# Causal attention on one core: the diagonal mask product opens the accumulation, and score products cover only the columns within reach

### Which function is being tuned?

```python
q = rope(heads(x @ W_q.T + b_q))
k = rope(heads(x @ W_k.T + b_k))
v = heads(x @ W_v.T + b_v)
scores = jnp.einsum('bhtd,bhsd->bhts', q, k)
causal = jnp.tril(jnp.ones((t, t), dtype=bool))
mask = jnp.where(causal, 0.0, -jnp.inf)
probs = jax.nn.softmax((scores + mask) / jnp.sqrt(jnp.float32(dh)), axis=-1)
out = jnp.einsum('bhts,bhsd->bhtd', probs, v)
out = out.transpose(0, 2, 1, 3).reshape(b, t, d)
return out @ W_o.T + b_o
...
x = _layernorm(x + attention(x))
x = _layernorm(x + experts(x))
```

### What was edited?

In both places the mask products are issued first, with `start=True`, and the score products after them, with `start=False` on the diagonal. The score product of strip `lane` is cut: in a max task to the keys up to the strip's last query, in a transposed score to the queries from the strip's first key on. Outside the diagonal nothing changes.

```diff
-                for lane in range(P // STRIP):
-                    own = slice(lane * STRIP, (lane + 1) * STRIP)
-                    last = M.matmul(dst[own, 0:w], QA[0:SPAN, h, bb * P + lane * STRIP:bb * P + (lane + 1) * STRIP], KA[0:SPAN, h, c * QT:c * QT + w],
-                                    start=True, stop=True, skip_group_check=True)
                 if diag:
                     for lane in range(P // STRIP):
                         own = slice(lane * STRIP, (lane + 1) * STRIP)
-                        last = M.matmul(dst[own, w - P + lane * STRIP:w], identb[:, own], mask_qk[:, lane * STRIP:P], start=False, stop=True, skip_group_check=True)
+                        last = M.matmul(dst[own, w - P + lane * STRIP:w], identb[:, own], mask_qk[:, lane * STRIP:P], start=True, stop=True, skip_group_check=True)
+                for lane in range(P // STRIP):
+                    own = slice(lane * STRIP, (lane + 1) * STRIP)
+                    wide = w - P + (lane + 1) * STRIP if diag else w
+                    last = M.matmul(dst[own, 0:wide], QA[0:SPAN, h, bb * P + lane * STRIP:bb * P + (lane + 1) * STRIP], KA[0:SPAN, h, c * QT:c * QT + wide],
+                                    start=not diag, stop=True, skip_group_check=True)
                 last.then_inc(max_ready, 1)
...
+                diag = kb >= i * BPT
+                if diag:
+                    for lane in range(P // STRIP):
+                        own = slice(lane * STRIP, (lane + 1) * STRIP)
+                        last = M.matmul(dst[own, q0:q0 + (lane + 1) * STRIP], identb[:, own], mask_kq[:, 0:(lane + 1) * STRIP], start=True, stop=True,
+                                        skip_group_check=True)
                 for lane in range(P // STRIP):
                     own = slice(lane * STRIP, (lane + 1) * STRIP)
-                    last = M.matmul(dst[own, q0:QT], KA[0:ROWS, h, kb * P + lane * STRIP:kb * P + (lane + 1) * STRIP], QA[0:ROWS, h, q0:QT],
-                                    start=True, stop=True, skip_group_check=True)
-                if kb >= i * BPT:
-                    for lane in range(P // STRIP):
-                        own = slice(lane * STRIP, (lane + 1) * STRIP)
-                        last = M.matmul(dst[own, q0:q0 + (lane + 1) * STRIP], identb[:, own], mask_kq[:, 0:(lane + 1) * STRIP], start=False, stop=True,
-                                        skip_group_check=True)
+                    first = q0 + lane * STRIP if diag else q0
+                    last = M.matmul(dst[own, first:QT], KA[0:ROWS, h, kb * P + lane * STRIP:kb * P + (lane + 1) * STRIP], QA[0:ROWS, h, first:QT],
+                                    start=not diag, stop=True, skip_group_check=True)
                 last.then_inc(st_ready, 1)
```

### What did one profiled run look like?

How to read it: one execution, slowest core, us unless ns; L and a number is a source line. 1 busy time by engine, 2 the same in 40 slices (tenths; PEclk the granted TensorE clock), 3 DMA queues, 4 the chain that set the end, 5 groups by cost and what they waited for, 6 DMA issues and landing times. The chain is left out here.

```text
span 634.0 us, 25423 instructions
## 1 busy us (share of the span) xinstructions
PE 555.2 (88%) x10686; PEld 384.2 (61%) x10686; DVE 482.0 (76%) x1121; ACT 388.9 (61%) x854; POOL 162.9 (26%) x251
## 2 busy tenths in 40 slices
PE   5788888999899999989999998889998989789930
PEld 2346535666457766557777466358474578789930
DVE  6878779898999999988989989989940056745525
ACT  2225336766667766767778776668789955444414
POOL 5716006000062010071000010240000024855545
PEclk9859889999999999999999999999999999999975
DMA  6532102201102101011010100010000011322142
GB/s 166 161 103 85 49 21 79 74 22 39 55 29 65 56 3 56 2 47 47 12 48 15 45 3 3 3 37 4 2 4 21 2 31 47 93 78 67 55 131 88
DMA packets 35260, 30.92 MB, mean 49 GB/s; under 512 B 4370, under 2 KB 32988, under 8 KB 35148
## 3 DMA queue, kind: packets, MB, share of 16 engines
q1 hardware_dynamic: 30336, 22.86, 12.6%
q0 software_dynamic: 2272, 4.72, 2.3%
q10 hardware_dynamic: 2540, 1.72, 0.9%
HBM read 12.80 MB, written 6.85 MB: 31 GB/s over the span
## 5 line engine op out<-in xcount | busy, mean ns | idle before, releaser
L813 ACT ACTIVATE probs<-scoresT 128x512 f32<-128x512 f32 (+3 forms) x640 | 306.4, 532 | 122.5 <-PE scoresT L1300 59.3
L943 DVE TENSOR_REDUCE mpart<-bank 128x1 f32<-128x512 f32 (+3 forms) x432 | 247.8, 602 | 26.1 <-PE bank L1230 12.7
L1295 PE MATMUL scoresT<-QA,KA 110*32 110x512 bf16 (+3 forms) x2560 | 248.6, 351 | 2.6 <-ACT probs L813 2.3
L1225 PE MATMUL bank<-KA,QA 107*32 107x512 bf16 (+3 forms) x1728 | 178.7, 358 | 15.7 <-DVE mpart L943 13.1
L1323 PE MATMUL bank<-probs,vaug 128*9 128x256 f32 (+2 forms) x2432 | 177.9, 357 | 3.8 <-ACT probs L813 1.5
L943 DVE TENSOR_REDUCE mpart<-scoresT 128x1 f32<-128x512 f32 (+1 forms) x208 | 125.5, 603 | 8.5 <-PE scoresT L1230 3.8
L1295 PEld LDWEIGHTS scoresT<-QA,KA 110*32 110x32 bf16 x2560 | 100.7, 97 | 41.3 <-issue 7.4
L1225 PEld LDWEIGHTS bank<-KA,QA 107*32 107x32 bf16 x1728 | 64.8, 97 | 56.1 <-DVE mpart L943 36.8
L1225 PE MATMUL scoresT<-KA,QA 107*32 107x512 bf16 (+3 forms) x832 | 89.7, 355 | 5.4 <-DVE mpart L943 5.1
L1323 PEld LDWEIGHTS bank<-probs,vaug 128*9 128x9 f32 x2432 | 71.9, 90 | 35.1 <-ACT probs L813 6.0
L609 POOL CAST msplit<-negm 128x16 bf16<-128x16 f32 x16 | 3.1, 197 | 262.6 <-DVE negm L950 262.6
(11 more groups left out here) (165 smaller groups left out, 494.1 us busy)
## 6 DMA issues: line engine op xcount, KB each, us to landing
KA<-late_use SPq DMA_DIRECT2D x27, 128.0 KB
QA<-pro SPq DMA_DIRECT2D x108, 32.0 KB
pro<-in_L_ffn_w SPq DMA_DIRECT2D x16, 176.0 KB, 2.4
pro<-routed_rows SPq DMA_DIRECT2D x39, 66.0 KB
pro<-const_cos_sin SPq DMA_DIRECT2D x8, 256.0 KB
pro<-expert_rows SPq DMA_DIRECT2D x4, 512.0 KB, 5.5
QA<-pro SPq DMA_DIRECT2D x18, 64.0 KB
xres<-in_L_attn_x SPq DMA_DIRECT2D x4, 256.0 KB, 7.9
```

What stands on the lines that cost most here:

```text
L813: nc.scalar.activation(probs[:, t % 2, hh, q0:QT], st[:, st_bank(m), q0:QT], ACT.Exp, scale=SCALE).then_inc(exp_done, 1)
L943: V.tensor_reduce(mpart[:, n % 4, c, bb * G + hh:bb * G + hh + 1], max_bank(k)[:, 0:w], X, ALU.max).then_inc(max_read, 1)
L1225: last = M.matmul(dst[own, 0:w], QA[0:SPAN, h, bb * P + lane * STRIP:bb * P + (lane + 1) * STRIP], KA[0:SPAN, h, c * QT:c * QT + w], start ...
L1295: last = M.matmul(dst[own, q0:QT], KA[0:ROWS, h, kb * P + lane * STRIP:kb * P + (lane + 1) * STRIP], QA[0:ROWS, h, q0:QT], start=True, sto ...
```

### How fast was the old version?

| | before |
|---|---|
| median of 3 runs | 637.09 us (633.62 to 638.41) |
| profiled execution, its own time | 635.88 us |
| its span in the trace | 634.0 us |
| PE busy | 555.2 us (88%) |
| PE weight loads busy | 384.2 us (61%) |
| VectorE busy | 482.0 us (76%) |
| ScalarE busy | 388.9 us (61%) |
| GpSimd busy | 162.9 us (26%) |

### What was predicted before the run?

PE was taken to set the pace only in places, mostly on the diagonal, with VectorE or ScalarE busy elsewhere. Savings of 1.4 and 2.2 us, perhaps doubled, were put at about 3.5 us: 637.1 - 3.5 = 633.6 us, range 628 to 639.

### What happened to the run time?

Change in run time: -0.88%.

| | before | changed |
|---|---|---|
| median of 19 runs each | 633.86 us (630.25 to 638.41) | 631.09 us (622.40 to 635.11) |
| ratio, with its 95% interval | | 0.9912 [0.9889, 0.9936] |
| profiled execution, its own time | 635.88 us | 633.72 us |
| its span, mean granted clock | 634.0 us, 0.961 | 631.9 us, 0.951 |
| PE, PE weight loads busy | 555.2, 384.2 us | 550.1, 350.1 us |

By the ratio the change saves 0.9%: 633.86 x (1 - 0.9912) = 5.6 us, with an interval of 4.1 to 7.0 us. The ratio leaves out slow executions, those more than 1.5% above their kernel's fastest: none of the kernel before, but six of the changed kernel's 19 (631.81 us and more, among them the profiled one), while the medians of all 19 lie 633.86 - 631.09 = 2.8 us apart. So the gain is between 2.8 and 5.6 us, by what is counted.

The account below looks back on a forecast made before the run.

Parts of the forecast that it names:

- At most 512 x 0.04 = 20 us back: PE's diagonal score products: 512 groups, each with its longest strip 96 columns or 0.04 us shorter, at most 20 us.
- Only part of it lies on the path, 1.4 us by VectorE and 2.2 us by ScalarE: Listed waits on masked products, 0.04 us saved each: VectorE's 35 give 1.4 us, ScalarE's 56 give 2.2 us.
- further stretches may double that: Stretches that PE paces without a listed wait might double the 1.4 and 2.2 us saved in listed waits.
- a weight load no longer hidden behind the short mask product: Diagonal groups: 0.1 us exposed in a fifth of 512 costs 10 us, giving 644 us; slower by over 1%: 0.08.

Follow-up runs that it names:

- the other occasion: The unedited changed kernel measured again beside the kernel before: 630.09 us against 639.21 us, ratio 0.9825 [0.9766, 0.9883].

### Why was the prediction right, and what it left out?

**The forecast and its size.** The prediction was 633.6 us, from 628 to 639, about 3.5 us faster; measured were 631.09 us and a ratio of 0.9912 [0.9889, 0.9936], which is 5.6 us; the medians lie 2.8 us apart. Direction and range held. The sum behind them was not right in all its terms, and that the time came so near is in part luck: in the traces the columns gave 5.6 us and the end of one standstill 2.6 us, and another standstill took most of it back.

**The main cause is the cut columns.** With the products cut and the old order kept, the kernel took 631.93 us against 638.05 us (ratio 0.9887 [0.9807, 0.9968]); with the new order and full widths it took 637.98 us (0.9975 [0.9925, 1.0025]), each step from 4 to 16 within 0.07 us of before. With the bursts of query loads spread out in both kernels, the change was worth 631.87 - 625.08 = 6.8 us, 5.6 us of them in steps 4 to 16.

That products without `start=True` may run over columns that the mask did not touch is what the Trainium skill says in "PSUM — Partial Sum Buffer", section "The four PSUM rules": an opening product clears the written-marks of the whole bank in its quadrant of 32 partitions, and a later one overwrites where the mark is clear. Each strip here is such a quadrant. No run here was made to test that rule.

**"At most 512 x 0.04 = 20 us back": a third of it was measured.** The prediction let the longest strip of each group count, 96 columns or 0.04 us less, and took from it what lies on the path. Measured is 6.8 / 512 = 0.013 us a group. One reason could be that a strip does not wait for its neighbours. In the kernel before, around 188 us:

```profile
188.26 0.38 PE L1295 MATMUL scoresT<-QA,KA 110*32 110x512 bf16 x1
188.29 0.22 PE L1230 MATMUL scoresT<-mask_qk,identb 128*32 128x128 bf16 x1
188.29 0.44 PE L1295 MATMUL scoresT<-QA,KA 110*32 110x512 bf16 x3
```

A strip of the next group (188.26) begins ahead of one mask product of the group before it (188.29). That product is 128 columns wide, so it is strip 0's, which the program issues first of the four. The Trainium skill has products beginning strictly in program order ("TensorE: Matmul & The Clock Gate", section "The mechanism"); this trace shows strips overtaking each other, here by 0.03 us, and the measurement decides. In a max task strip 0 carried 128 mask columns and strip 3 carried 32, in a transposed score the other way round, so over a pair of groups every strip carried 160. After the change every strip carries 32 in each, 64 in a pair. Where both kinds alternate and strips drift freely, a pair would save 96 columns, not each group, and an estimate of the bound is 256 x 0.04 = 10 us. But then a change of one kind alone would leave one strip with all its 160 columns in a pair and save next to nothing, and that is not what the runs show: in nine steps free of standstills the max tasks alone saved 2.6 us and the transposed scores alone 1.2 us, together about the 4.0 us of the whole change. So the surpluses do not simply cancel, and how much of the missing two thirds is drift and how much is time off the path stays open.

Equal widths also show on the page: weight loads, which overlap when strips start together, cover 350.1 us instead of 384.2 us, and 352.8 us with the products cut in the old order.

**"Only part of it lies on the path, 1.4 us by VectorE and 2.2 us by ScalarE": the split was the wrong way round.** It counted only listed waits. With the max tasks changed alone, nine steps free of standstills got 2.6 us shorter; with the transposed scores alone, 1.2 us; with both, 4.0 us. A product that a reduction waits for may now end earlier also where the wait was too short to be listed; that was not looked at by itself. The two terms add up to 3.6 us; only the allowance that "further stretches may double that" reaches the 5.6 and 6.8 us.

**The rival, a weight load no longer hidden behind the short mask product, 10 us:** the new order alone left the steps unchanged within 0.07 us. It does not exist here in a size that these runs can tell.

**What the prediction did not have at all: bursts of query loads that stop the engines, depending on where they fall.** The kernel before lost 2.6 us to its burst at 279 us. In the changed kernel that burst cost little, but the one at about 184 us, which had cost nothing, stopped PE, VectorE and ScalarE for some 3.5 us: 81 matmuls in 5.8 us where the kernel before had 156 in 5.9 us, and so in both traces of the changed kernel. Step 7 got 3.7 us longer by it, and step 8 between 0.9 and 2.6 us longer, with the clock at its lower level for part of it. With that burst alone spread out, the steps fell by 5.3 us together and the median from 630.09 to 625.85 us. These terms have opposite signs: in steps 4 to 16 the columns give 5.6 us, the burst of before 2.6 us, and the changed kernel's bursts take back 5.8 to 7.9 us, which leaves 2.4 and 0.3 us in its two profiled executions. The times of many executions show more: 5.6 us by the ratio and 2.8 us between the medians, and on the other occasion 639.21 x (1 - 0.9825) = 11.2 us and 9.1 us. Steps 1 to 3 and the share of executions with a standstill make up the rest, and how much of it each makes stays open.

What stops the engines inside a burst is open too. The bytes moved and the loads issued are the same in the good and the bad case (DMA shares 0.31 and 0.30), and the engines wait for something that the trace does not name. Shown is that nine loads issued without a pause set it off at some positions, and that a pause between them ends it. The standstills lie only in the two bursts that overlap GpSimd's indirect stores, which run every 1.26 us in the good and the bad case alike; whether those stores are needed for it was not tried, as no run moved them.

### What carries over to other kernels?

Where several strips share PE side by side, the longest strip of each group gives only a bound for a cut, 20 us here, of which 6.8 us came. Where the gain of each half drowns in the spread of the times, compare the steps of the traces: they gave 2.6 and 1.2 us where both intervals of the ratio held 1. When a small saving early in a tuned pipeline moves later DMA bursts, compare the two traces step by step; two steps that grew by 6.3 us hid nearly all of the 6.6 us that the shorter ones gave in one trace. Pausing between the loads of a burst that is not urgent took 4.2 us off the median here.

### What did the hardware show that was not expected?

- During one of SyncE's bursts of nine loads, 0.65 us apart, VectorE waited 2.7 us and ScalarE 2.2 us with no releaser on record, and PE began work only at the burst's beat. It came in the traces of all kernels with cut columns and back-to-back loads at about 184 us (84 matmuls in 5.9 us with the products cut but the old order), and not with the new order alone (156 in 5.9 us). Bursts that do not overlap GpSimd's indirect stores never showed it; in them VectorE was busy for 5.1 us or more of 5.9 us.
- The strips of one group need not start in program order: the next group's product began 0.03 us before strip 0's mask product of the group before it.
- After that standstill the mean granted clock was 0.57 over 8.0 us, mostly the lower of its two levels. A gap of some 3.5 us thus came to 6.3 us over its two steps.
